# One-hot matrices of the unweighted passes: one tensor_scalar per step instead of one tensor_tensor per four steps

## The edit

In the unweighted passes four instructions, each with one column of destinations as its scalar operand, take the place of one instruction over four steps with two broadcast operands. The signal after the last is the same. The weighted pass is as before.

```diff
                         else:
-                            ins = dve.tensor_tensor(
-                                hot[:, q:q + HALF, :], k.iota[:, :].unsqueeze(1).to_broadcast([P, HALF, P]),
-                                k.rel[o][:, bass.ds(step + q, HALF)].unsqueeze(2).to_broadcast([P, HALF, P]),
-                                ALU.is_equal)
+                            for n in range(HALF):
+                                ins = dve.tensor_scalar(hot[:, q + n, :], k.iota[:, :],
+                                                        k.rel[o][:, bass.ds(step + (q + n), 1)], None, ALU.is_equal)
                         ins.then_inc(s.onehot_ready.sem, 1)
```

## The computation

```python
# layer 0, twice
msgs = jnp.take(h, src, axis=0)
agg = jax.ops.segment_sum(msgs, dst, num_segments=N_NODES)
# layer 2, once, with a weight per edge
msg = h[row] * norm[:, None]
out = jax.ops.segment_sum(msg, col, num_segments=n) + b
# layer 3, three times
x = jax.ops.segment_sum(msgs, dst, num_segments=n) + b[l]
```

## Where the time went without the edit

| what | value |
|---|---|
| time, median of 3 runs | 7673.46 us (7671.39 to 7674.57) |
| the profiled execution, its time | 7686.89 us |
| the profiled execution, its span | 7685.3 us |
| GpSimd busy | 4758.4 us, 62% |
| VectorE busy | 4320.5 us, 56% |
| TensorE busy | 4949.5 us, 64% |
| ScalarE busy | 3504.3 us, 46% |
| gathers of the six passes | 2352, 2372.1 us |
| unweighted one-hot matrices | 980 instructions, 661.7 us |
| weighted one-hot matrices | 784 instructions, 214.9 us |
| additions of the addend | 588 instructions, 403.9 us |

### Profiler output for the unedited kernel

One profiled execution on the slowest core, in us unless ns is written; L12 is line 12 of the kernel. 1 busy time (PEld: TensorE's weight loads), 2 busy tenths in 40 slices (PEclk: granted clock), 3 DMA queues, 4 the chain that ended last, 5 costly groups with the idle time before them and its releaser, 6 DMA issues. The chain is left out here.

```text
span 7685.3 us, 147390 instructions
## 1 busy us (share of the span) xinstructions
PE 4949.5 (64%) x26744; PEld 3840.9 (50%) x26745; DVE 4320.5 (56%) x14095; ACT 3504.3 (46%) x9444; POOL 4758.4 (62%) x5143
## 2 busy tenths in 40 slices
PE   4766663557956586888886666567544456566565
PEld 2333222557945575655655555553233455555555
DVE  7888883223422396444455676446788544444444
ACT  2666661333323365222223476335577555455333
POOL 2777772774177623777772113774588777777777
PEclk9888986778977798999998988778655577777777
DMA  1222323335723497555555655556555445455566
GB/s 46 79 77 78 81 74 104 95 101 195 255 87 101 137 367 277 163 163 166 164 163 167 202 190 181 151 160 227 187 171 172 138 147 151 134 155 149 170 205 190
DMA packets 659013, 1195.23 MB, mean 156 GB/s; under 512 B 181233, under 2 KB 197172, under 8 KB 658886
## 3 DMA queue, kind: packets, MB, share of 16 engines
q1 hardware_dynamic: 465830, 751.31, 30.1%
q0 software_dynamic: 188448, 427.79, 19.1%
q10 hardware_dynamic: 4608, 14.92, 0.7%
HBM read 740.93 MB, written 453.18 MB: 155 GB/s over the span
## 5 line engine op out<-in xcount | busy, mean ns | idle before, releaser
L1148 POOL DMA_INDIRECT ring<-table,staged x2352 | 2372.1, 1009 | 715.1 <-issue 619.1
L1226 PE MATMUL ps<-ring,hot 128*128 x9408 | 1842.0, 371 | 1292.8 <-DVE hot L1189 1084.3
L1226 PEld LDWEIGHTS ps<-ring,hot 128*128 128x128 f32 x9408 | 1671.6, 273 | 1463.6 <-issue 1461.1
L1189 DVE TENSOR_TENSOR hot<-iota,rel_dst 128x512 f32<-128x512 f32 x980 | 661.7, 690 | 1638.5 <-POOLq L1128 1306.0
L1652 POOL DMA_DIRECT2D table<-out x294 | 159.1, 541 | 726.3 <-ACT out L1737 267.9
L1253 ACT ACTIVATE sums<-ps,mean_scale 128x128 f32<-128x128 f32 x784 | 224.1, 368 | 714.2 <-PE ps L1226 714.0
L660 POOL DMA_INDIRECT rec_src<-staged_src,place x392 | 378.5, 965 | 232.5 <-issue 129.5
L600 PE MATMUL ps<-onehot_tile,from_on 128*128 128x392 bf16 x782 | 301.7, 386 | 300.8 <-DVE pos L499 299.4
L499 DVE CUSTOM_DVE_ANT_0 products<-onehot_tile,ps 128x392 bf16<-128x392 bf16 x784 | 402.8, 548 | 159.4 <-DMA rec_dst<-staged_dst,place 157.0
L2226 POOL DMA_INDIRECT nj<-table,staged_ij x392 | 384.8, 982 | 119.5 <-issue 117.7
L660 POOL DMA_INDIRECT rec_dst<-staged_dst,place x392 | 378.3, 965 | 119.4 <-issue 119.4
(11 more groups left out here) (403 smaller groups left out, 11286.0 us busy)
## 6 DMA issues: line engine op xcount, KB each, us to landing
seed<-table SPq DMA_DIRECT2D x392, 256.0 KB
table<-out POOLq DMA_DIRECT2D x294, 256.0 KB
agg<-sums SPq DMA_DIRECT2D x196, 256.0 KB, 2.1
h<-table SPq DMA_DIRECT2D x196, 256.0 KB
agg<-agg SPq DMA_DIRECT2D x196, 256.0 KB
addend<-residual SPq DMA_DIRECT2D x196, 256.0 KB
x<-residual SPq DMA_DIRECT2D x196, 256.0 KB
table<-total SPq DMA_DIRECT2D x196, 256.0 KB, 2.1
```

Of the source, the lines that this page charges most:

```text
L1148: pool.indirect_dma_start(ring[:, q * D:(q + 1) * D], None, table, bass.IndirectOffsetOnAxis(ap=staged[:, b, q:q + 1], axis=0)).then_inc(k ...
L1189: ins = dve.tensor_tensor(hot[:, q:q + HALF, :], k.iota[:, :].unsqueeze(1).to_broadcast([P, HALF, P]), k.rel[o][:, bass.ds(step + q, HALF) ...
L1226: pe.matmul(flat[:, bass.ds(banks[q], D)], hot[:, region * REGION + q, :], ring[:, bass.ds(slots[q], D)], start=False, stop=True, skip_gro ...
```

## On the chip

The kernel needs nearly the same time, 0.24% less.

The changed kernel takes 7656.22 us (median of 20 runs, 7647.42 to 7661.52) against 7674.24 us for the kernel before (20 runs); the ratio is 0.9976, 95% interval 0.9969 to 0.9983. That is 18 us faster where 85 us were forecast. The two profiled executions differ by 25 us: spans of 7685.3 us before and 7660.0 us after. Their times lie 12.7 and 5.3 us above the medians, so some 7 of the 25 us belong to these two executions and not to the change.

What follows compares the result with a forecast made beforehand. GpSimd's gathers were taken to pace the graph passes. Gains of 52 us in the first two passes and 33 in the last three sum to 85 us, giving 7,588 us, range 7,550 to 7,635.

Steps and rivals of the forecast that it cites:

- GpSimd paces the passes and VectorE's own time does not: Graph passes: GpSimd issues 392 indirect gathers, filling 70 to 75% of the time; VectorE has idle time.
- the tensor_tensors hold up gathers: Unweighted first pass: a gather starting during a pair of one-hot tensor_tensors takes 1.33 us, against a median of 0.955 beside tensor_scalars.
- 26 us would go in each of the first two passes: First two passes: gathers fall from 402.76 us to the weighted pass's 376.54, 26 us each, 52 together.
- a half would take 1.07 us: One-hots of a half: four tensor_scalars take about 1.07 us in place of 0.69, off the path.
- the last three passes would gain 10 to 12 us each: Last three passes: additions remain and still hit some gathers, so 10 to 12 us gained each, 33 together.
- The excess over the weighted pass: Last three passes: a gather averages 1.009 us against 0.961 in the weighted pass, 19 us a pass.
- a tensor_scalar hardly holds up a gather: Weighted pass: gathers beside its tensor_scalars have a median of 0.955 us and never exceed 1.063.
- the reason given, the two inputs: One-hots: a tensor_tensor with two inputs in SBUF holds up the start of a gather; no separate size given.
- The feared other side: Single-pointer tensor_scalars hold up GpSimd too; 0.38 us more on half of 980 halves, 186 us, about 7,860 us; slower 0.07.

## Looking back

### Why the prediction was right for two passes and wrong for three

The main cause of the measured outcome: GpSimd's gathers pace the graph passes, and a gather that starts while VectorE runs a long instruction, here a tensor_tensor of 0.68 us, is held up until shortly before the end of that instruction. The change takes the one-hot tensor_tensors away. Where they were the only ones, in the first two passes, it gains 54.5 us. In the last three passes the additions of the addend are such tensor_tensors too; with the one-hots gone they meet the gathers earlier in their run, and the gathers there take 1203.6 us in place of 1188.8. With the changed one-hots and the addition in four one-input parts of 128 columns, which left the addend out, the kernel took 7589.0 us, 0.9906 of before, against 0.9976 for the change as it is: that is where the missing gain lies.

- That GpSimd paces the passes and VectorE's own time does not: right. The run with the most VectorE work, the four-part additions at 4639.8 us busy, took 7589.0 us, 0.9906 of before; the change as it is, with VectorE at 4529.0 us busy, takes 0.9976.
- That the tensor_tensors hold up gathers, and that 26 us would go in each of the first two passes: right. They went from 522.0 and 523.2 to 495.2 and 495.5 us. With the change in these two passes alone the kernel took 7619.4 us, 0.9939 of before.
- That a half would take 1.07 us: too high. It was priced by the weighted tensor_scalar with its two pointers (0.341 us each); with one pointer an instruction takes 0.282 us and a half 0.91 to 0.93 us in the median of a pass, 0.86 to 1.09 over all. That cost shows only at the ends of the last passes, some 3 us each.
- That the last three passes would gain 10 to 12 us each: the step that failed, in its sign. They went from 517.0, 517.1 and 520.7 to 520.2, 526.3 and 526.9 us: 18.6 us lost where 33 were to be gained. The excess over the weighted pass was put down to the one-hots and halved for the additions. The trace before already showed otherwise: of the 70 us by which gathers were held up there, 55 lay with the additions and only 15 with the one-hots, which run first and are mostly over when the next gather starts, 0.98 us after they began. So there was little to win. And the additions don't stay where they were: behind four tensor_scalars one starts later after the half's beginning, 0.79 in place of 0.61 us in the median. In one pair of halves it started 0.87 in place of 0.61 us in, just ahead of that gather, and held it up by 0.47 in place of 0.19 us. The additions' share rose from 55 to 82 us. With the addition put ahead of the one-hots, the same instructions took 7635.1 us, 0.9959 of before, and the three passes 1538.7 us in place of 1573.4: the place counts, though by the ratios alone the two kernels are not quite apart.
- That a tensor_scalar hardly holds up a gather: right for 128 columns, not as a rule. One of 512 columns (0.479 us), put in for the addition in the changed kernel, still held up 21 to 29 gathers a pass. Nor is the reason given, the two inputs, borne out: under these one-input instructions 174 gathers began 0.1 us or more after the instruction's start with 0.2 us or more of it left, in that kernel and in the kernel before with the same additions, and nine in ten were late by what was left less 0.12 to 0.13 us. The 182 gathers that began likewise under the two-input additions before were late by the same rule. So a short instruction helps because little of it is left, and not because it reads one input. A one-input instruction as long as the tensor_tensor was not tried.
- The feared other side, that the longer halves come onto the path at 0.38 us each, did not happen: in the first two passes, with the same longer halves, the time fell by the whole of the forecast.

The Trainium skill, "SBUF — State Buffer", section "Who interferes with whom", says that a VectorE instruction with two inputs in SBUF contends with a GpSimd instruction that reads SBUF, and that the later one waits. The trace agrees for the gather that comes later: the one that started at 6305.21 us under an addition that ended at 6305.81 was 0.47 us late. The other direction did not show in the tensor_tensors: of the 980 one-hot tensor_tensors before, 769 began under a running gather, and none of these took over 0.723 us, at a median of 0.692. It does show in the tensor_scalars of the changed kernel: of the 826 that began 0.45 to 0.75 us after the start of a gather of usual length (under 1.01 us), 667 took over 0.33 us, up to 0.53, in place of 0.282; of the 1204 that began elsewhere in such a gather, 1 did.

### What to carry to other kernels

When an instruction that blocks another engine is taken away, list all long ones that are left on that engine, and look in the timeline where each will then stand against the blocked engine's starts: what is left moves, and may block more than the one that went. Attribute a stretched instruction to the one whose end ends the stretch, stage by stage, before a gain seen in one stage is carried to another. Where an engine has idle time, more but shorter instructions can beat fewer and longer ones, because a neighbour waits only for the one that is running: with four one-input additions of 0.28 us, which left the addend out, in place of one of 0.68, VectorE worked 111 us more and the kernel took 0.9906 of before in place of 0.9976.

### What the runs showed of the hardware

- A two-input tensor_tensor of 512 columns takes 0.68 us; a tensor_scalar over the same 512 columns takes 0.479, and over 128 columns 0.277 to 0.282. From 128 to 512 columns of the same addition that is (479 - 277) / 384 = 0.53 ns a column. The Trainium skill, "VectorE: DVE Perf Modes", in its perf-mode tier table, gives tensor_scalar on fp32 in SBUF the double rate and tensor_tensor the single one; the trace agrees in direction, 0.479 against 0.683 us for one instruction.
- The delay of a gather follows what is left of the VectorE instruction at its start: in the changed kernel 0.60 us were left of the addition at 6305.21, and the gather was 0.47 us late; in the trace before 0.31 us were left at 6303.68, and it was 0.19 us late. In both the difference is 0.12 to 0.13 us. Of a one-input tensor_scalar over 512 columns 0.39 us were left when a gather began at 6179.40, and that gather took 1.21 us in place of 0.945: 0.27 us late, a difference of 0.12.
